# Experts' second product in three passes of high and low parts, the attention's projections in plain f32

### What is the reference?

```python
# layer 0, experts (LoRA parts are folded into the weights by the kernel)
h1 = _lora_in(xf, W1, b1, A1, B1)          # 128 -> 8 x 256
h3 = _lora_in(xf, W3, b3, A3, B3)
g = jax.nn.silu(h1) * h3
y_e = _lora_out(g, W2, b2, A2, B2)         # the second product: 8 x 256 -> 128
y = jnp.einsum('te,ted->td', gates, y_e)
...
# layer 1, attention
qkv = jnp.einsum('bse,ehd->bshd', x, qkv_w) + qkv_b    # the projections
q, k, v = jnp.split(qkv, 3, axis=-1)
logits = jnp.einsum('bqhd,bkhd->bhqk', q, k)
...
probs = jax.nn.softmax(logits, axis=-1)
attn = jnp.einsum('bhqk,bkhd->bqhd', probs, v)
return jnp.einsum('bqhd,hde->bqe', attn, out_w) + out_b
```

### What does the change do?

The second product is made in three passes: ScalarE copies the gated chunk `vg` to a high part, VectorE subtracts it for the low part, and the set-up splits W2 in high and low. The gating is made by VectorE in one step for all items, no longer by GpSimd (`s=None`, `g=9`). The projections become one plain f32 matmul each; their weights come by three DMAs straight into `wq`, `wk`, `wv`, the normed input has no split, and the query's scale goes to the activation that reads its product. The tables of places change with it.

```diff
 B = dict(pitch=24, o_pitch=24,
-         PE=dict(q=8, k=9, S=(14, 22, 29), T=(27, 37, 41), V=(50, 46, 42, 41), o=56),
-         ACT=dict(q=8, x=(18, 27, 32), T=(28, 38, 43), k=12, attn=51),
+         PE=dict(q=8, k=9, S=(14, 21, 29), T=(27, 37, 42), V=(50, 45, 42, 41), o=54),
+         ACT=dict(q=8, x=(18, 27, 32), T=(28, 38, 43), k=11, attn=51),
...
-         POOL=dict(n=(15, 24, 36)),
+         POOL=dict(n=(15, 26, 34)),
...
 E = dict(pitch=10,
-         PE=dict(G=0, h3=2, h1=6, w2=19, turn=171),
-         ACT=dict(G=0, t=7, out=165),
-         DVE=dict(u=3, v=8, res=173, g=None),
-         POOL=dict(s=8),
+         PE=dict(G=0, h3=2, h1=6, w2=18, turn=180),
+         ACT=dict(G=0, t=7, out=168, hi=12),
+         DVE=dict(u=3, v=8, res=179, g=9, l=13),
+         POOL=dict(s=None),
...
 E_FIRST = dict(pitch=5,
-               PE=dict(G=2, h3=1, h1=4, w2=10, turn=109),
-               ACT=dict(G=5, t=5, out=122),
-               DVE=dict(u=4, v=5, res=114, g=7),
+               PE=dict(G=4, h3=3, h1=4, w2=15, turn=110),
+               ACT=dict(G=5, t=5, out=115, hi=10),
+               DVE=dict(u=4, v=6, res=118, g=10, l=11),
...
-            job("qkv", (raw_qkv, qkv_w.rearrange("e h c -> e h c")))
+            job("qkv", *((dst[:], qkv_w[:, :, n * DH:(n + 1) * DH]) for n, dst in enumerate((wq, wk, wv))))
...
+            def e_hi(it, m):
+                if m >= 2:
+                    need(act, it, "E", "pw2", m - 2)
+                need(act, it, "E", "gg", m)
+                done("E", "ghi", act.activation(vgh[:, m % 2, :], vg[:, m % 2, :], ACT.Copy))
...
-                done("F", "ah", affine(flat(zF), src, 1, it + OFF["F"], CA, SA))
-                done("F", "ah", affine(hBh[:], src, 1, it + OFF["F"], CA, SA))
+                done("F", "ah", affine(hB[:], src, 1, it + OFF["F"], CA, SA))
...
                 if m >= 2:
-                    need(dve, it, "E", "pw2", m - 2)
+                    dve.wait_ge(EV["E"]["glo"].sem, (it + OFF["E"]) * NM + m - 1)
...
-            def f_lo(it):
-                need(dve, it, "F", "ah", 1)
-                done("F", "vhl", dve.tensor_tensor(hBl[:], flat(zF), hBh[:].bitcast(F32), ALU.subtract))
+            def e_lo(it, m):
+                need(dve, it, "E", "ghi", m)
+                done("E", "glo", dve.tensor_tensor(vgl[:, m % 2, :], vg[:, m % 2, :], vgh[:, m % 2, :].bitcast(F32),
+                                                   ALU.subtract))
...
-                need(pe, it, "E", "gg", m)
-                done("E", "pw2", pe.matmul(psum[:, table("E", it)["bank"]["y"], :], w2t[:, m, :], vg[:, m % 2, :],
-                                           start=False, stop=(m == NM - 1)))
-
+                need(pe, it, "E", "glo", m)
+                y, hi, lo = psum[:, table("E", it)["bank"]["y"], :], vgh[:, m % 2, :], vgl[:, m % 2, :]
+                pe.matmul(y, w2h[:, m, :], hi, start=False, stop=False)
+                pe.matmul(y, w2h[:, m, :], lo, start=False, stop=False)
+                done("E", "pw2", pe.matmul(y, w2l[:, m, :], hi, start=False, stop=(m == NM - 1)))
...
-                dst = claim(it, f"V{k}")
-                pe.matmul(dst, hBh[:, tok], half(wvh), start=True, stop=False)
-                pe.matmul(dst, hBh[:, tok], half(wvl), start=False, stop=False)
-                filled(pe.matmul(dst, hBl[:, tok], half(wvh), start=False, stop=True), it, f"V{k}")
+                filled(pe.matmul(claim(it, f"V{k}"), hB[:, t * P:(t + 1) * P],
+                                 wv[:].rearrange("p h c -> p (h c)")[:, n * S:(n + 1) * S], start=True, stop=True),
+                       it, f"V{k}")
...
-                dst = claim(it, f"{part}{j}")
-                hi, lo = (w[:, 2 * j:2 * j + 2, :].rearrange("p a c -> p (a c)")
-                          for w in ((wqh, wql) if part == "q" else (wkh, wkl)))
-                filled(three(dst, hi, lo, hBh[:], hBl[:]), it, f"{part}{j}")
+                w = (wq if part == "q" else wk)[:, 2 * j:2 * j + 2, :].rearrange("p a c -> p (a c)")
+                filled(pe.matmul(claim(it, f"{part}{j}"), w, hB[:], start=True, stop=True), it, f"{part}{j}")
```

More of the change, by code:

```diff
@@ L98 @@
          bank=dict(S=(3, 3, 3), T=(5, 5, 5), q=5, k=3, ap=1))
 E = dict(pitch=10,
-         PE=dict(G=0, h3=2, h1=6, w2=19, turn=171),
-         ACT=dict(G=0, t=7, out=165),
-         DVE=dict(u=3, v=8, res=173, g=None),
-         POOL=dict(s=8),
+         PE=dict(G=0, h3=2, h1=6, w2=18, turn=180),
+         ACT=dict(G=0, t=7, out=168, hi=12),
+         DVE=dict(u=3, v=8, res=179, g=9, l=13),
+         POOL=dict(s=None),
          bank=dict(h1=(0, 0), h3=(0, 0), G=0, y=2))
-F = dict(PE=dict(turn=196, V=(203, 203, 207, 207, 208, 211, 212, 217)),
+F = dict(PE=dict(turn=196, V=(202, 202, 202, 206, 206, 213, 213, 216)),
@@ L106 @@
          ACT=dict(ln=195),
-         DVE=dict(ln=(179, 2), lo=199),
+         DVE=dict(ln=(179, 2)),
          bank=dict(V=(5, 6, 5, 6, 5, 6, 5, 6), turn=7))
 C = dict(pitch=2,
-         PE=dict(res=59, turn=78, logit=80, gt=100, G=168, P=170, out=199),
-         ACT=dict(attn=51, aff=79, exp=88, gh=103, out=185),
-         DVE=dict(res=59, ln=(61, 1), top=79, gates=91, glo=102, P=167, out=200),
+         PE=dict(res=56, turn=77, logit=80, gt=101, G=168, P=170, out=200),
+         ACT=dict(attn=48, aff=79, exp=83, gh=101, out=189),
@@ L113 @@
+         DVE=dict(res=56, ln=(59, 1), top=79, gates=97, glo=107, P=167, out=203),
          bank=dict(cG=(6, 6), cy=2, res=7, turn=7, logit=7, gt=7, out=7))
-D = dict(PE=dict(turn1=34, gate=(52, 55, 57, 60), res=81, turn2=103, logit=130, gt=155),
-         ACT=dict(aff1=35, gate=(53, 53, 58, 61), cell=64, out=79, aff2=106, hi=157, exp=135, gh=156),
-         DVE=dict(ln1=(16, 1), inc=57, cell=60, hid=63, res=80, ln2=(85, 1), lo=165, top=134, gates=144, glo=157),
+D = dict(PE=dict(turn1=36, gate=(52, 53, 57, 60), res=81, turn2=107, logit=126, gt=152),
+         ACT=dict(aff1=39, gate=(52, 52, 57, 60), cell=60, out=76, aff2=111, hi=157, exp=132, gh=156),
+         DVE=dict(ln1=(17, 1), inc=57, cell=60, hid=62, res=80, ln2=(85, 1), lo=167, top=129, gates=144, glo=157),
@@ L122 @@
                  y=(201, 203, 209, 213, 217, 218, 229, 233), fill=(7, 6, 18, 23, 20, 22, 38, 59, 194, 87, 91, 90)),
-         ACT=dict(w1=(15, 16, 18, 22), w3=(43, 44, 48, 52), qkv=(113, 131, 136)),
+         ACT=dict(w1=(15, 16, 18, 22), w3=(43, 44, 48, 52), w2=(62, 67, 69, 75)),
          DVE=dict(mod=(5, 31), b1=(3,), w1=(13, 17, 19, 30), b3=(29,), w3=(42, 45, 49, 53), b2=(53,),
-                  w2=(62, 67, 69, 75), qkv=(114, 132, 138), t=(196, 198, 204, 208, 212, 216, 224, 225),
-                  y=(214, 242)),
+                  w2=(63, 68, 70, 76), t=(196, 198, 204, 208, 212, 216, 224, 225), y=(214, 242)),
          bank=dict(mod=(0, 0), b1=(5,), w1=(3, 4, 5, 6), b3=(4,), w3=(3, 4, 5, 6), b2=(1,), w2=(3, 4, 5, 6),
@@ L144 @@
                ACT=dict(ln=195),
-               DVE=dict(ln=(120, 2), lo=185),
+               DVE=dict(ln=(120, 2)),
                bank=dict(V=(5, 5, 1, 6, 5, 6, 5, 6), turn=1))
@@ L304, in program @@
         w3h, w3l = sb("w3h", [P, NM, P], F32R), sb("w3l", [P, NM, P], F32R)
[L305 to L308, removed]
+        w2h, w2l = sb("w2h", [P, NM, P], F32R), sb("w2l", [P, NM, P], F32R)
+        wq, wk, wv = sb("wq", [P, H, DH]), sb("wk", [P, H, DH]), sb("wv", [P, H, DH])
         wo = sb("wo", [P, NP, P])
@@ L330, in program @@
         vg = sb("vg", [P, 2, S])
+        vgh, vgl = sb("vgh", [P, 2, S], F32R), sb("vgl", [P, 2, S], F32R)
         gate_b = sb("gate_b", [P, 2, S])
-        hBh, hBl = sb("hBh", [P, S], F32R), sb("hBl", [P, S], F32R)
+        hB = sb("hB", [P, S])
         qs = sb("qs", [P, 2, S])
@@ L372, in program @@
         o = 4608
-        raw_qkv = arena[:, o:o + H * 3 * DH].rearrange("p (h c) -> p h c", h=H)
-        o += H * 3 * DH
         raw_c = [arena[:, a:a + 4096] for a in (0, 9984)]
@@ L416, in program @@
         EV = dict(
-            U=events("U", mod=2, b1=1, hi1=4, w1=4, b3=1, hi3=4, w3=4, b2=1, w2=4, hiq=3, qkv=3, t=NE, y=2),
+            U=events("U", mod=2, b1=1, hi1=4, w1=4, b3=1, hi3=4, w3=4, b2=1, w2=4, hi2=4, t=NE, y=2),
             D=events("D", vz=2, ah=3, vhl=1, agate=4, vm=1, vc=1, atc=1, vh=1, ays=1, vx=1,
                      vlc=1, vlg=1, aex=1, vgt=1, agh=1, vgl=1, chain=1),
-            E=events("E", aG=NE, at=NM, vu=NM, vv=NM, gs=NM, gg=NM, pw2=NM, ays=1, vx=1),
-            F=events("F", vz=1, ah=2, vhl=1, aV=4, vV=4, chain=1),
+            E=events("E", ghi=NM, glo=NM, aG=NE, at=NM, vu=NM, vv=NM, gs=NM, gg=NM, pw2=NM, ays=1, vx=1),
+            F=events("F", vz=1, ah=1, aV=4, vV=4, chain=1),
             B=events("B", aq=NP, kk=NP, vnm=4 * NP, aex=8 * NP, vr=3 * NP, gP=4 * NP,
@@ L499, in plan @@
             for at, _ in here(it, p, "PE", "F", "turn"):
-                banks.use(at, "f_turn", table("F", at)["bank"]["turn"], ("F", "ah", 1))
+                banks.use(at, "f_turn", table("F", at)["bank"]["turn"], ("F", "ah", 0))
```

(45 more changed lines are left out.)

### What does the profiler show before the change?

The page is one execution under the profiler, slowest core; times in us unless marked ns, Lnnn a source line. Parts: engine busy times, 40 slices in busy tenths (PEclk is TensorE's granted clock), DMA queues, the critical chain, the costliest instruction groups (busy, mean ns, idle before and its releaser), DMA issues.

```text
span 1447.4 us, 21235 instructions
## 1 busy us (share of the span) xinstructions
PE 1344.4 (93%) x7250; PEld 783.9 (54%) x7250; DVE 794.8 (55%) x2111; ACT 794.4 (55%) x1862; POOL 618.9 (43%) x503
## 2 busy tenths in 40 slices
PE   7896999999999999999999999999999999988885
PEld 6663555555555555555555555555555555545442
DVE  5777645555655565555755565555845454434234
ACT  1323566655665566556665566555664666566640
POOL 3000456445562446435562455435463456423320
PEclk8999899999999999999999999999999999999996
DMA  7400000000000000000000000000000000000000
GB/s 214 131 1 0 1 1 1 1 1 0 1 1 15 1 1 1 1 16 1 1 2 0 16 0 1 1 15 1 1 1 0 9 1 1 1 8 1 1 8 7
DMA packets 20420, 16.94 MB, mean 12 GB/s; under 512 B 5893, under 2 KB 16602, under 8 KB 20186
## 3 DMA queue, kind: packets, MB, share of 16 engines
q1 hardware_dynamic: 19760, 14.75, 3.6%
q10 hardware_dynamic: 554, 0.84, 0.2%
HBM read 13.49 MB, written 2.10 MB: 11 GB/s over the span
## 4 chain that ended last, share of the span: by engine, by line
PE 72%; DVE 14%; ACT 7%; issue 6%; POOL 1%; ACTq 0%; DMA 0%; DVEq 0%; POOLq 0%
PE psum L1556 10%; PE psum L1585 9%; PE psum L1571 8%; PE psum L1366 7%; PE psum L1516 7%; PE psum L1367 5%; PE psum L1368 5%; DVE negmax L1136 4%; PE psum L1616 3%; PE psum L1599 3%; ACT arena L822 3%; PE psum L1485 2%; PE psum L1486 2%; PE psum L1362 2%; PE psum L1607 2%
## 5 line engine op out<-in xcount | busy, mean ns | idle before, releaser
L675 POOL TENSOR_TENSOR arena<-arena,rden 128x1024 f32<-128x1024 f32 (+3 forms) x256 | 323.0, 1272 | 549.5 <-DVE rden L1142 549.4
L822 ACT ACTIVATE arena<-psum,negmax 128x512 f32<-128x512 f32 (+3 forms) x512 | 263.6, 526 | 164.0 <-DVE negmax L1136 158.3
L1136 DVE TENSOR_REDUCE negmax<-psum 128x2 f32<-128x1024 f32 (+3 forms) x256 | 204.9, 822 | 126.9 <-PE psum L1560 125.0
L683 POOL TENSOR_TENSOR tmp_s<-act_t,vg 128x512 f32<-128x512 f32 x112 | 142.9, 1276 | 213.0 <-DVE vg L1102 213.0
L1556 PE MATMUL psum<-ks,qs 64*128 64x512 f32 (+3 forms) x1024 | 199.0, 478 | 14.2 <-ACT arena L822 12.3
L837 ACT ACTIVATE arena<-psum 128x1024 f32<-128x1024 f32 (+3 forms) x256 | 173.1, 706 | 65.5 <-PE psum L1571 65.5
L1585 PE MATMUL psum<-arena 128*64 128x128 f32 (+3 forms) x1024 | 192.6, 457 | 1.0 <-DVE x L1163 0.9
L1571 PE MATMUL psum<-ident,arena 128*128 128x128 f32 x1280 | 176.8, 277 | 5.7 <-ACT arena L802 3.4
L1571 PEld LDWEIGHTS psum<-ident,arena 128*128 128x128 f32 x1280 | 143.3, 140 | 65.2 <-issue 46.9
L1092 DVE SCALAR_TENSOR_TENSOR tmp_u<-psum,cols,gate_b 128x512 f32<-128x512 f32 x128 | 95.8, 748 | 110.5 <-PE psum L1368 105.4
L685 POOL TENSOR_TENSOR vg<-tmp_s,vg 128x512 f32<-128x512 f32 x112 | 143.4, 1280 | 8.8
(11 more groups left out here) (235 smaller groups left out, 2132.1 us busy)
## 6 DMA issues: line engine op xcount, KB each, us to landing
x<-in_L_attn_input_seq SPq DMA_DIRECT2D x8, 256.0 KB, 3.7
arena<-in_L_ffn_w_out SPq DMA_DIRECT2D x2, 1024.0 KB, 5.5
out_x<-x SPq DMA_DIRECT2D x8, 256.0 KB, 2.3
arena<-in_L_attn_qkv_w SPq DMA_DIRECT2D x1, 1536.0 KB, 8.2
arena<-in_L_ffn_W SPq DMA_DIRECT2D x1, 1024.0 KB, 5.8
wo<-in_L_attn_out_w SPq DMA_DIRECT2D x1, 512.0 KB, 8.9
act_t<-in_L_wmod ACTq DMA_DIRECT2D x1, 384.0 KB, 4.1
vg<-in_L_wmod ACTq DMA_DIRECT2D x1, 384.0 KB, 5.5
```

The lines of the kernel that those rows point to most:

```text
L675: done("B", "gP", pool.tensor_tensor(p, p, rden[:, j % 2, i, :].unsqueeze(2).broadcast_to([P, 2, (TILES[i] + 1) * P]), ALU.mult))
L683: done("E", "gs", pool.tensor_tensor(tmp_s[:], act_t[:, m % 2, :], vg[:, m % 2, :], ALU.mult))
L822: done("B", "aex", act.activation(tile_prob(i)[:, a], tile_scores(it, i)[:, a], ACT.Exp, bias=negmax[at], accum_out=den[at]))
L1136: done("B", "vnm", dve.reduce_max(negmax[:, j % 2, i, :], tile_scores(it, i), AX_X, negate=True))
```

### How fast was the old version?

| | before |
|---|---|
| time, median of 3 | 1447.46 us |
| profiled execution, its own time / span | 1449.13 / 1447.4 us |
| mean granted TensorE clock | 0.981 |
| TensorE busy | 1344.4 us (93%) |
| VectorE busy | 794.8 us (55%) |
| ScalarE busy | 794.4 us (55%) |
| GpSimd busy | 618.9 us (43%) |
| chain that ended last, by engine | PE 72%, DVE 14%, ACT 7%, issue 6%, POOL 1% |

### What was predicted before the run?

The prediction took TensorE as the limit in the middle of the kernel. Its terms summed as 1447.5 + 11 - 3 + 2 + 2 = about 1459 us, taken as 1457; no range was given.

### Did it help?

The kernel needs nearly the same time, 0.23% more.

The kernel after takes 1452.92 us (median of 20 runs, 1450.67 to 1454.21) against 1449.11 us before (20 runs): the ratio is 1.0023, 95% interval 1.0016 to 1.0030. That is 3.8 us more. The forecast was about 1457 us, 9.5 us more than the 1447.5 us on record then; the direction is as forecast, and the change less than half as large.

What follows compares the result with a forecast made beforehand.

Steps and rivals of the forecast that it cites:

- the 2 us that the forecast then took off: Whole kernel: from the sum of about 1459 us it took 1457, since plain f32 may hide other loads.
- What bounds the middle: Between 460 and 620 us TensorE is the limit, busy 154.85 of 160 us; VectorE 92.79, GpSimd 79.06.
- the 20 forecast: Middle: moved gating, added subtractions add about 20 us to VectorE per 160, to some 113; 1 or 2 us of stalls.
- 2 us for the start: First 60 to 140 us, VectorE already busy 63.72 of 80: 16 more subtractions make 11 us, counted as 2 us.
- The net of the forms: TensorE's path, 0.86 against 0.69 us: second product wins 22 us over 128, projections lose 33 over 192; net 11 more.
- places taken as given: TensorE products behind heads' half-array work: the extra 0.20 us is paid by either form, so not in the sum.
- The low part of the normed input: It goes; its waits held TensorE for 3.2 us in all, so 3 us are taken off.
- The strongest way to the other side: Second product pays 1.06 us now, 0.69 beside the first product: wins 47 us against 33, near 1433 us; no chance given.

Runs made afterwards that it cites:

- run 348: Not a run label: in the whole run of the kernel before, 348 entries into half-array work were counted, against 306 in the kernel after.

### Why the forecast had the direction and missed the size

**The cause of the measured 3.8 us.** Four steps lead from the kernel before to the kernel after, each measured. The projections in plain f32 alone, in the kernel before, cost 21.3 us (1449.2 to 1470.5). The work moved between the other engines and the other new places together add 2.2 us, within the uncertainty (1472.7, the kernel after with the second product in plain f32 and the third turn at its old place). The second product in three passes takes 11.4 us away (1461.3). The third turn, a group of transposes of the probabilities on TensorE, at place 42 instead of 41 takes another 8.4 us away (1452.9). Taken in the other order the turn is worth 12.7 us and the second product 7.1. So the two forms are a loss of about 10 us, and one number in the table of places, which has nothing to do with either form, gives back most of it. With that number at its old value the kernel after took 1461.3 us, close to the 1459 us that the forecast's terms add up to; the 2 us that the forecast then took off, since plain f32 may hide other loads, have no run behind them.

**What bounds the middle: right.** TensorE was busy for 155.68 of 160 us after, 154.85 before. VectorE went from 92.79 to 104.95 us there, 12.2 us of the 20 forecast. The new gating and subtraction did take 22.5 us of that stretch (16 of each, 11.34 and 11.12 us); the forecast missed that other steps of VectorE become shorter, such as the normalising one of the last section, which was slow beside GpSimd's gating. With the other places it cost no more than the 2.2 us above. The forecast gave 2 us for it and 2 us for the start, where the kernel after is 1.0 us late.

**The net of the forms: right by two errors that cancel.** The forecast was 33 us lost on 192 projections and 22 us won on 128 second products, net 11, from 0.86 us against 3 x 0.23 us in the chain of waits. Summed over the trace from start to start, the projections in plain f32 alone raised TensorE's time for whole-array products from 701.5 to 726.1 us, 0.128 us each, and the three passes of the second product lowered it from 728.6 to 712.6 us, 0.125 us each. So the difference of the forms is 0.13 us and not 0.17 in this mixture. By the clock the loss was 21.3 us, and the win 11.4 us with the turn at 41 and 7.1 us with it at 42. That both parts were off by much the same share left their net at 9.9 us; the forecast had no reason to expect that, so this is luck. The two savings share waits: in the kernel after, putting the second product back in plain f32 adds 13.5 us to those products, but the waits fall from 95.9 to 88.2 us.

What makes up the missing 0.04 us was not tested, but 0.01 is rounding (2 x 0.43 against 3 x 0.233 us), and the trace of the kernel after shows a part for the second product: behind turns a first pass takes 0.31 to 0.32 us instead of 0.23, while the first half of a plain f32 product takes 0.43 us there as elsewhere. Between 300 and 1100 us 30 of its 80 second products stand behind turns, which makes 0.03 us on the average of them. For the projections the cause stays open.

The Trainium skill (FP8 and Floating Point Precision, TensorE Precision Notes) counts four passes for true f32. The traces agree nearly: a 128x512 product in f32 is recorded as only two matmuls, but these are 0.43 us apart, and a pass on a high or low part takes 0.23 us, so f32 costs as much as 3.7 such passes.

**The step that failed: places taken as given.** The forecast saw that a product behind heads' work costs 0.20 us more (1.06 against 0.86, 0.43 against 0.23), said rightly that either form pays it, and dropped it from the sum. It is paid at each change between whole-array products and the heads' products on half of the array (64 rows or 64 columns), and the number of such changes is set by the tables of places, which the diff changes. The forecast had no term for that number. Before, the third turn (whole array) stood at place 41 between the products of probabilities and values for block 3 of the keys (41) and block 2 (42), counted from 0. At place 42 it comes behind both. Over items 1 to 5 the traces have 230 entries into half-array work before and 200 after (in the whole run 348 and 306); TensorE's time for heads' products, turns and small products falls by 10.7 us there, while whole-array products rise by 6.6 us and the waits stay at 25 us: that is the middle that became 4.1 us faster. Moving that one turn in the kernel before, with both forms untouched, made 205 entries there (313 in the whole run) and 1437.8 us, 11.4 us less; moving it back in the kernel after made 230 entries and cost 8.4 us. One detour costs 0.35 us in the chain of waits: 0.37 us + 0.80 us + 0.58 us with a pass of 0.43 us behind them, against 0.80 us + 0.81 us with one of 0.23 us.

The Trainium skill (TensorEngine Tiling (Array Packing), Key Properties) says that changing the tiling mode drains TensorE. The trace shows a cost at each change: start to start, the last pass ahead of such a change takes 0.33 us instead of 0.23, and the first pass after it 0.34 instead of 0.23, before any wait for data; whether a drain makes it, or a weight load that is not hidden, the runs do not tell. In the kernel after (start us, us; the first row stands behind heads' work, 64*128 and 128*64 are half of the array):

```profile
662.60 0.51 PE L1496 MATMUL psum<-vgh,w2h 128*128 128x512 f32 x1
662.94 0.39 PE L1497 MATMUL psum<-vgl,w2h 128*128 128x512 f32 x1
663.17 0.39 PE L1498 MATMUL psum<-vgh,w2l 128*128 128x512 f32 x1
663.40 0.40 PE L1479 MATMUL psum<-gTD,sel_r 128*128 128x512 f32 x1
663.73 0.87 PE L1557 MATMUL psum<-arena 128*64 128x128 f32 x8
664.53 0.88 PE L1543 MATMUL psum<-ident,arena 128*128 128x128 f32 x6
665.16 0.48 PE L1345 MATMUL psum<-hAh,w3h 128*128 128x512 f32 x1
665.48 0.39 PE L1346 MATMUL psum<-hAl,w3h 128*128 128x512 f32 x1
```

**The end of the run pays with little return.** From the 49th of the 64 output projections to the last one TensorE makes some 35 projections of queries, keys and values and only 12 second products. There the kernel after loses 3.5 us, the kernel before with f32 projections alone 4.0 us. The forecast summed over the whole kernel and had this inside its net, but not where it would fall.

**The low part of the normed input: not seen as a gain.** The forecast took 3 us off for waits on it. Those waits on VectorE are gone, but waits on the exponentials grew (at the scores, before and after: us in total, times, longest), and the sum of waits is 98.0 us before and 95.9 after.

```profile
PE psum L1556 <- ACT arena L822: 12.3, 14, 1.3
```

```profile
PE psum L1528 <- ACT arena L817: 19.9, 22, 2.9
```

**The strongest way to the other side** had the second product win 47 us, at 0.37 us each, by standing beside the first product. It won 0.125 us each: where a plain f32 product pays the change, the three passes or the product behind them pay it too.

### What carries over to other kernels?

When a change comes with a new order, price the order by itself: count in the old and the new list how often TensorE goes from whole-array products to half-array ones and back, and multiply by the price of one change in the chain of waits. Here 35 fewer changes in the kernel before took 11.4 us off, against 12 us by 0.35 us each; 41 fewer in the kernel after took 8.4 us off, against 14. So the product is an upper estimate. One number was worth as much as the better form on 128 products, and the best of the measured kernels is the one before with that number changed (1437.8 us). A saving on the full engine is also not additive: the second of two savings of about 12 us brought 7 or 8, and TensorE's waits grew from 86.3 to 95.9 us over both.

### What did the runs show of the hardware?

GpSimd stretched VectorE's normalising step. Its scaling of a 128x128 block from SBUF to SBUF takes 0.34 us in the kernel after (128 instructions, none above 0.35). Before, 110 of the 128 took that, and the 18 that ran beside GpSimd's gating took 0.60 to 1.44 us, 1.12 on average. VectorE's groups by form, first before and then after (busy us, mean ns):

```profile
L1003 DVE TENSOR_SCALAR zD<-x,mvD,yD 128x128 f32<-128x128 f32 x64 | 31.9, 560 | 0.4
```

```profile
L997 DVE TENSOR_SCALAR zD<-x,mvD,yD 128x128 f32<-128x128 f32 x64 | 17.9, 342 | 0.6
```

The Trainium skill (SBUF — State Buffer, Who interferes with whom) says that VectorE in a mode with two ports and GpSimd take a shared pair of ports whole, so that one waits for the other. The rows agree that the step takes longer beside GpSimd; in which mode it ran they do not show.

VectorE's added gating and subtraction take 167.5 us (the two rows below, less the 11.0 us of gating that VectorE had before), but its busy time rose by 107 us only. Of the difference 14 us is this normalising step and 9 us are the low parts of the normed input and of the projections' weights, which are no longer made; the rest, in other small steps and in overlaps, was not followed up. TensorE and not VectorE was the full engine; what this brought in time was not measured.

```profile
L1111 DVE TENSOR_TENSOR vgl<-vg,vgh 128x512 fp32r<-128x512 f32 x128 | 88.8, 694 | 29.0 <-ACT vgh L775 28.4
L1103 DVE SCALAR_TENSOR_TENSOR vg<-act_t,vg 128x512 f32<-128x512 f32 x128 | 89.7, 701 | 3.4 <-DVE qD L988 0.4
```
